# Second stage of a decoder layer, third quarter: order of the next context's split pieces on ScalarE and VectorE

### Which function is being tuned?

```python
x = x + linear_attention(layernorm(x), Wq, Wk, Wv, Wo, proj)       # first stage
# second stage: cross-attention to ctx (64, 77, 128), 16 heads of 64, then the FFN
lat = layernorm(layernorm(x)) * ln_l_w + ln_l_b
ctx = layernorm(ctx_1024) * ln_c_w + ln_c_b
q, (k, v) = lat @ Wq, split(ctx @ Wkv)
attn = softmax(clip(q @ k.T * scale, -11, 11))
x = x + (attn @ v) @ Wo + bo
x = x + layernorm(x) @ sign(weight).T
```

### Which lines change?

ScalarE's `ct_hi_step` moves from ahead of the third quarter's first exponentials to behind its copies of the transposed probabilities. VectorE's `ct_lo_step` moves from ahead of `exp_sums` to behind it. No operation is added or dropped, and TensorE's list stays as it is.

```diff
                                 g_ev_part((q + 1) % NQ, QH * (u + 1), (0, 1))
-                            if q == 2 and not last:
-                                ct_hi_step(g + 2)
                             if not (first and q < 2):
                                 act.wait_ge(p_ready, 3 * (u - 1))
                             exp_part(q, u, (0, 1))
...
                             if previous:
                                 pt_inner_ev(u - 1)
+                            if q == 2 and not last:
+                                ct_hi_step(g + 2)
                             if q == 1 and not first:
                                 acc_ev_step(g)
...
                                 g_lo_part((q + 1) % NQ, QH * (u + 1), (2, 3))
+                            exp_sums(u, q)
                             if q == 2 and not last:
                                 ct_lo_step(g + 2, m_use(g, first, last, "ct"))
-                            exp_sums(u, q)
                             if q == 3 and not first:
                                 ft_lo_step(g)
```

### What did one profiled run look like?

The page is one execution under the profiler, slowest core; times in us unless marked ns, Lnnn a source line. Parts: engine busy times, 40 slices in busy tenths (PEclk is TensorE's granted clock), DMA queues, the critical chain, the costliest instruction groups (busy, mean ns, idle before and its releaser), DMA issues. The chain is left out here.

```text
span 1337.0 us, 46770 instructions
## 1 busy us (share of the span) xinstructions
PE 1296.0 (97%) x18133; PEld 1079.7 (81%) x18133; DVE 1059.3 (79%) x2486; ACT 991.2 (74%) x2008; POOL 462.8 (35%) x462
## 2 busy tenths in 40 slices
PE   8899999999999999999978999999999999999995
PEld 7788888888888888888757888888888888888884
DVE  5887777787777777777746888898888888988874
ACT  6777777778777787777737787777777777777772
POOL 2222222222222222222224443535544434354431
PEclk9999999999999999999979999999999999999998
DMA  9300000000000000000000011100011111000110
GB/s 245 88 3 1 0 0 0 0 0 0 0 0 0 0 0 0 0 0 0 2 2 26 27 34 33 33 27 18 22 33 33 33 33 33 26 14 26 33 35 16
DMA packets 41825, 29.39 MB, mean 22 GB/s; under 512 B 3195, under 2 KB 36923, under 8 KB 41787
## 3 DMA queue, kind: packets, MB, share of 16 engines
q1 hardware_dynamic: 41627, 28.82, 7.8%
q10 hardware_dynamic: 160, 0.03, 0.0%
HBM read 17.83 MB, written 11.01 MB: 22 GB/s over the span
## 5 line engine op out<-in xcount | busy, mean ns | idle before, releaser
L730 POOL TENSOR_TENSOR a_fq<-a_e_q,a_r_q 128x512 f32<-128x512 f32 x128 | 164.8, 1287 | 465.5 <-ACT a_e_q L606 465.5
L1042 POOL TENSOR_TENSOR b_pm<-b_e,b_rsum 128x1024 f32<-128x1024 f32 x64 | 122.5, 1915 | 354.6 <-DVE b_rsum L1526 354.6
L768 DVE TENSOR_TENSOR a_am<-PS,causal 128x512 f32<-128x512 f32 x256 | 164.3, 684 | 29.0 <-PE PS L422 29.0
L603 ACT ACTIVATE a_r_q<-PS 128x512 f32<-128x512 f32 x128 | 76.7, 599 | 146.8 <-PE PS L350 146.8
L786 DVE TENSOR_TENSOR a_ot_lo<-PS,a_ot_hi 128x512 fp32r<-128x512 f32 x128 | 88.5, 691 | 92.2 <-ACT a_ot_hi L625 92.2
L430 PEld LDWEIGHTS PS<-a_v,a_am 64*64 64x64 f32 x6144 | 119.0, 134 | 48.6 <-issue 48.6
L430 PE MATMUL PS<-a_v,a_am 64*64 64x65 f32 x6144 | 142.9, 222 | 7.1 <-DVE a_on L781 2.9
L1504 DVE TENSOR_TENSOR b_g_lo<-PS,b_g_hi 128x308 fp32r<-128x308 f32 x256 | 110.8, 472 | 43.3 <-ACT b_g_hi L1330 43.3
L422 PE MATMUL PS<-a_fq,a_fk 64*64 64x128 f32 (+1 forms) x4096 | 109.7, 244 | 1.1 <-issue 1.1
L1369 ACT ACTIVATE b_e<-PS 128x308 f32<-128x308 f32 x256 | 107.1, 433 | 4.3 <-PE PS L1073 2.6
L1330 ACT ACTIVATE b_g_hi<-PS 128x308 fp32r<-128x308 f32 x256 | 103.9, 434 | 6.5 <-PE PS L1073 4.7
(11 more groups left out here) (213 smaller groups left out, 3734.2 us busy)
## 6 DMA issues: line engine op xcount, KB each, us to landing
vo_there<-rawv SPq DMA_DIRECT2D x64, 104.0 KB
b_vo<-vo_there SPq DMA_DIRECT2D x32, 208.0 KB
CX<-in_ctx SPq DMA_DIRECT2D x1, 2464.0 KB
out_x<-X SPq DMA_DIRECT2D x16, 128.0 KB, 1.9
out_x<-X SPq DMA_DIRECT2D x32, 64.0 KB, 2.1
X<-in_x SPq DMA_DIRECT2D x2, 768.0 KB, 13.3
rawv<-in_L_attn_Wq SPq DMA_DIRECT2D x1, 512.0 KB, 3.6
rawo<-in_L_attn_Wk SPq DMA_DIRECT2D x1, 512.0 KB, 4.9
```

Of the source, the lines that this page charges most:

```text
L730: pool.tensor_tensor(fq[:, p % 2], e_q[:], r_q[:], ALU.add).then_inc(fq_done, 1)
L768: dve.tensor_tensor(am[:, p % 2, j].rearrange("k (c e) s -> k c e s", e=2), PS[:, B_A + j, :].rearrange("k (c e s) -> k c e s", e=2, s=S), ...
L1042: pool.tensor_tensor(pm[:, q % 2].rearrange("s p i b c -> s (p i) b c"), keys, factor.broadcast_to([128, 2 * QH, 2, KM]), ALU.mult).then_i ...
```

### What were the times without the change?

| | before |
|---|---|
| median of 3 runs | 1339.14 us (1338.81 to 1340.45) |
| profiled execution | 1338.7 us, span 1337.0 us |
| mean granted TensorE clock | 0.991 |
| busy, TensorE / VectorE / ScalarE / GpSimd | 97% / 79% / 74% / 35% |

### What happened to the run time?

Run time went up by 2.8%.

| | before | after |
|---|---|---|
| median, runs side by side | 1339.8 us (1338.81 to 1342.53, 4 runs) | 1377.7 us (1374.11 to 1382.93, 4 runs) |
| profiled execution / its span | 1338.7 / 1337.0 us | 1375.36 / 1373.6 us |
| mean granted TensorE clock | 0.991 | 0.980 |
| busy, TensorE / VectorE / ScalarE / GpSimd | 97 / 79 / 74 / 35% | 95 / 79 / 73 / 34% |
| third quarter to third quarter, inner groups | 38.3 us | 40.0 us, or 41.5 us |

The kernel is slower: ratio 1.0283, 95% interval 1.0242 to 1.0323. The last line of the table is from start to start of the high part (L1335) in the trace; after, 5 of the 13 inner periods are 40.0 us and 8 are 41.4 to 41.5 us.

The account below looks back on a forecast made before the run. TensorE was taken to bound the second stage; the later bank release was counted as 14 groups x 0.6 us = 8.4 us slower. Forecast 1347.5 us, 8 in 10 between 1342.5 and 1351.5; slower 0.82.

Parts of the forecast that it names:

- The bank is freed late: Third quarter, value projection: TensorE waits for PSUM bank 7 until about 1074.95, 0.6 us later than before, 14 groups, 8.4 us.
- The low part's second operation is done before the fourth quarter's first matmul needs it: VectorE's low part, third quarter: its second operation ends in time for TensorE's fourth quarter, so no wait was counted there.
- The gain of 0.25 us a group from ScalarE's move: Third quarter, second pair of scores: exponentials start about 0.9 us earlier, TensorE's wait goes; at most 4 us over 15 groups.
- The prediction's way to the other side, 1335.5 us: If VectorE reaches the sums some 0.8 us earlier, bank 7 is free in time, 0.25 us a group remain; faster: 0.08.

### Why was the prediction wrong?

The kernel became 38 us slower (1339.8 to 1377.7 us); the prediction had the direction right and said 8 us. The main cause of the outcome is a collision that the change set up. VectorE's low part, two operations that complete the split of the next group's context, now stands behind the sums of the exponentials. Its last operation starts just after GpSimd's product of the probabilities and ends just behind it, so that it takes 1.86 us instead of 0.38, and TensorE waits for it some 1.0 us before the fourth quarter of 14 groups. Four steps of the prediction, one by one:

*The bank is freed late: held, size near.* The prediction let the low part's first operation, now behind clip, sums and reciprocal, free PSUM bank 7 some 0.6 us too late for the value projection, TensorE's next work in that bank, in each of 14 groups, 8.4 us in all. With the whole change and GpSimd's product held back until the low part was done, only this wait (0.72 us) was left: a group took 38.8 us against 38.3 before, 0.47 us more, and the span 1342.6 us against 1337.0, 5.6 us more.

*"The low part's second operation is done before the fourth quarter's first matmul needs it": this is the step that failed.* It holds only with the duration of before, 0.38 us, and the prediction did not look at the new neighbour on GpSimd. The reciprocal that ends VectorE's sums is what releases GpSimd's 1.9 us product; the low part, put right behind it, follows with an operation of 0.49 us and then the one that collides. With VectorE's move alone the operation also took 1.87 us and the kernel 1364.9 us, period 40.0 us; with GpSimd held back it took 0.38 us and the kernel 1346.2 us, period 38.8 us. That is 1.2 us a group, 18.0 us between the two spans (1360.6 and 1342.6); some 0.6 us of the 18.0 was there when the group loop began, after a shorter stretch of the lower clock in the second kernel (granted clock from 680 to 705 us 0.80 against 0.73). These two kernels differ in ScalarE's order as well. With the long operation that leaves the period alone, which is 40.0 us with either order; with GpSimd held back only the new order was run.

The trace of before had the sign. Once, early in the second stage, the very same operation stood beside a product of GpSimd and took 0.89 us instead of 0.38, starting 0.33 us after that product and ending 0.18 us behind it:

```profile
726.13 1.04 POOL L175 TENSOR_TENSOR b_ln_x<-b_ln_x,b_factor_lat 128x512 f32<-128x512 f32 x1
726.46 0.89 DVE L1491 TENSOR_SCALAR b_ctn_lo<-b_cy,lnc_b_sb 128x308 fp32r<-128x308 f32 x1
```

And in a third quarter, on VectorE and GpSimd of the kernel before:

```profile
1067.87 1.02 POOL L165 TENSOR_TENSOR b_factor_lat<-b_var_lat,minus_half 128x4 f32<-128x4 f32 x1
1068.53 0.17 DVE L89 TENSOR_TENSOR m_sum<-st 128x4 f32<-128x4 f32 x1
1068.61 0.16 DVE L90 TENSOR_TENSOR m_dif<-st 128x4 f32<-128x4 f32 x1
1068.68 0.16 DVE L91 TENSOR_TENSOR sq_sum<-st 128x4 f32<-128x4 f32 x1
1068.85 1.05 POOL L171 TENSOR_TENSOR b_ln_x<-X,b_mean_lat 128x512 f32<-128x512 f32 x1
1068.88 1.04 DVE L93 TENSOR_SCALAR b_mean_ffn<-m_sum 128x4 f32<-128x4 f32 x1
...
1069.84 0.16 DVE L94 TENSOR_SCALAR var_part<-sq_sum 128x4 f32<-128x4 f32 x1
...
1070.04 1.04 POOL L175 TENSOR_TENSOR b_ln_x<-b_ln_x,b_factor_lat 128x512 f32<-128x512 f32 x1
1070.09 1.01 DVE L97 TENSOR_TENSOR b_var_ffn<-var_part,sq_dif 128x4 f32<-128x4 f32 x1
...
1071.18 1.01 POOL L165 TENSOR_TENSOR b_factor_ffn<-b_var_ffn,minus_half 128x4 f32<-128x4 f32 x1
```

Operations on four elements a partition take 0.16 us as GpSimd goes from one operation to the next (L94), and 1.04 and 1.01 us when they start 0.03 to 0.05 us after one of GpSimd's; each ends 0.02 us behind it. Such a VectorE operation, six times too long for its size, waits in time that the profile counts as busy.

The Trainium skill, SBUF — State Buffer, "Who interferes with whom", says that VectorE and GpSimd share a pair of ports to SBUF, which whichever issues first holds for its whole instruction; it names `tensor_scalar` in a two-port mode, and operations with two SBUF inputs against a GpSimd operation that reads SBUF, as those that need it. For GpSimd's products this case's traces agree: 1.86 us when the operation starts 0.22 us after GpSimd's, 0.34 us when it starts 0.3 us before it. For GpSimd's power of four elements (L165) they differ, and the measurement decides: three VectorE operations with two SBUF inputs each (L89 to L91) took 0.16 to 0.17 us inside its 1.02 us. And with the change in place it was GpSimd's power that was held, 1.44 us instead of 1.01: it ended 0.04 us behind VectorE's clip of the exponentials, which had started 0.61 us after it.

*The clock: not in the prediction.* It counted the time of the wait and nothing behind it. After, TensorE's granted clock fell to half right behind the two waits in most groups, and a group with such a stretch took 41.5 instead of 40.0 us. Nine stretches at 1.5 us are 13.5 us; the span of the full change is 13.0 us above that of VectorE's move alone, which has the same 40.0 us period and no such stretch in the group loop. The bridge is then 5.6 us for the bank, 18.0 for the stretched operation, 13.0 for the clock: 36.6 us between the spans, each a difference of single executions.

*The gain of 0.25 us a group from ScalarE's move: gone on arrival.* ScalarE's move put the high part, its share of the split, behind the exponentials, and TensorE's wait for the exponentials did disappear. But with this move alone the kernel took 1343.3 us, ratio 1.0015 (0.9992 to 1.0038), and TensorE waited 0.4 us a group for VectorE's low part of the attention output (`b_ot_lo`) instead. There VectorE sets the pace. The prediction's way to the other side, 1335.5 us, kept the 0.25 us if VectorE reached its sums 0.8 us earlier; no run had that, and with the bank freed in time but VectorE no earlier the gain did not come. Inside the full change, the earlier TensorE merely stands longer at the bank, 0.74 us against 0.34 with VectorE's move alone, and it is then that the clock falls. Four runs with ScalarE's move and four without show that the two go together (mean clocks 0.976 to 0.981 against 0.988 to 0.991). A wait of 0.72 us at the bank without the second wait brought no fall in the group loop; what else decides, with no fall in five of the 14 groups that had both, stays open.

### What carries over to other kernels?

Before moving an operation of VectorE, look at what GpSimd runs at its new time, and at rows where operations of that kind stood beside GpSimd before. Where they were stretched, price the operation at GpSimd's end and not at its own duration. Such rows show operations far too long for their size, without any wait beside them. Not every neighbour collides: VectorE's residual sum, with one input in PSUM, took 0.68 us in the middle of GpSimd's product and 0.68 us away from it. A move that only lets TensorE arrive earlier at a wait gains nothing, and waits can cost clock on top: here 1.5 us in each of nine groups.

### What was not expected of the hardware?

A VectorE operation of 0.38 us became 1.86 us without any wait of its own on record: all of it counts as busy, and only TensorE's wait behind it, 1.0 us, is shown as one. A difference of half a microsecond between two starts (0.3 us ahead of GpSimd's product, or 0.2 us behind it) went with 0.34 or 1.86 us for the same operation. And TensorE's granted clock fell to 0.50 in 9 places right behind waits of 0.74 and 1.02 us; with waits of 0.34 and 1.01 us in the same two places, and the same period, it stayed at 1.00.
